# Layer norms of the finished tokens moved from the ends of VectorE's lists to their middle, their roots from VectorE to GpSimd

## Chip, core and metric

One core of one Trainium2 chip. The metric is the device time of one execution in microseconds, the median over the runs; lower is better.

## The reference

A gated cross-attention layer followed by a mixture of experts. x is 8 batches of 256 tokens of 256 values, the context 8 batches of 1601 rows of 128.

```python
x = x + tanh(g_xattn[0]) * xattn(layernorm(x), ctx)   # 16 heads of 128, RMS norms of q and k
x = x + tanh(g_ffn[0]) * ffn(layernorm(x))            # top 1 of 8 experts, and a shared one
def layernorm(x, eps=1e-5): return (x - mean(x)) / sqrt(var(x) + eps)
```

The second layernorm, ahead of the experts, is what the change is about: it needs each token's value after all 16 heads have been added.

## The kernel before

Numbers are split in two fp16 halves (hi and lo), and each product is three matmuls (lines 352 to 354). The tokens of a batch are two tiles of 128 (QT = 2, NT = 16 tiles in all). The attention runs over 8 batches times 16 heads, one "period" per head, and every engine has a written list of steps for a period (lines 107 to 109); a slot {i} is filled with work for the next batch's keys, of which the last batch has none. Steps of up to six heads are in flight in one period.

VectorE's list for head h: T0 to T3 take the four parts of the scores out of three PSUM banks, multiply them with the keys' inverse norms and take the maximum (`scaled`, line 1461; T0 and T1 belong to the first token tile, T2 and T3 to the second, and odd parts share the middle bank with even ones). O is ot_lo of head h-3 (line 1495). D is a reciprocal, M0 and M1 are the softmax's bias (line 1475), L is pq_lo of the second tile of head h-1 (line 1490), E and F are the low halves of q and of q times the keys' weights, A adds head h-3 to the tokens (`add_head`, line 1500), W takes the query's mean square in even heads. F waits for ScalarE's qp_hi.

TensorE's list: S2 to S7 and N0, N1 are the eight score products (N0 and N1 those of the next head), Q and U query products, D0 to D12 the product of probabilities and context for head h-2, V its projection for head h-3. A score product waits until VectorE has taken out what stood in its bank: N1 waits for T3 of the head before, S3 for T0.

GpSimd's list for a head (line 740): `low_half` (line 676), pq_lo of the first token tile, which waits for ScalarE's pq_hi; a small multiplication; in even heads `query_norms`, a root of 11 chained steps (`root`, line 367); and in batches 0 to 6 the splitting of the experts' weights. SyncE (line 540) issues the transposes of pq_hi and pq_lo into pt_hi and pt_lo, one queue in order, and the load of rk_bcast, the keys' inverse norms. At the end of the last batch it also loads the router's and the shared expert's weights.

The finished tokens: at the end of VectorE's list in the last batch stands `last_batch(h)` (line 1510). Heads 4 to 10 have two `bn_stats` each, for tiles 0 to 13 (those of batches 0 to 6). Head 11 has 14 `bn_aggr`, the addition of epsilon and a root of 11 chained steps on VectorE (`token_rsqrt` with `rsqrt`, line 356). Heads 12 to 15 have 4, 4, 4 and 2 `token_norm` (line 1429), each 128x256 fp32 from x_all to xn2 in SBUF. The last batch's own two tiles are normalized after the attention (`last_tokens`, line 1565). TensorE's `token_t` (line 874) transposes the normalized tiles after the last batch and waits for them in pairs.

```python
if 4 <= h < 11:
    ln_stat(range(per * (h - 4), min(per * (h - 3), NT - QT)))
elif h == 11:
    ln_aggregate(range(NT - QT))
    dve.wait_ge(ln_aggr, NT - QT)
    token_rsqrt(0, NT - QT)
elif 12 <= h < 16:
    for t in range(4 * (h - 12), min(4 * (h - 11), NT - QT)):
        token_norm(t)
```

Of the kernel before, what the change touches and what calls it, by code (L numbers as in the profile page):

```python
# [28 lines left out]
ALU = mybir.AluOpType  # L29
# [5 lines left out]
EPS = 1e-5  # L35
# [45 lines left out]
def flamingo_layer(nc, x, ctx, g_xattn, g_ffn, Wq, Wk, Wv, Wo, gq, gk,  # L81
                   router_w, gate_up, down, sh_gate, sh_up, sh_down, out):
    B, SQ, DM = x.shape
    KV, DC = ctx.shape[1], ctx.shape[2]
    D = gq.shape[0]
    H = Wq.shape[1] // D
    QT, KT = SQ // P, DM // P
    NT = B * QT
# [5 lines left out]
    E, _, F2 = gate_up.shape  # L94
# [11 lines left out]

    PE_STEPS = "S2 {0} Q S3 V D0 D1 S4 D2 D3 {1} D4 S5 D5 D6 D7 P S6 {2} D8 D9 S7 D10 U {3} D11 D12 N0 N1 {4}"
    ACT_STEPS = "O A1 {0} H1 E {1} A0 F {2} H0 {3} {4}"
    DVE_STEPS = "T0 O D T1 {0} M0 L E T2 {1} F A T3 {2} M1 W {3} {4}"
    RING = [["", "C0", "", "", ""]] + [["K0", "K1", "K2", "K3", ""] for _ in range(12)] + [[""] * 5 for _ in range(3)]  # L110
    for c, h, slot in ((1, 4, 2), (2, 8, 1), (3, 11, 2)):
        RING[h][slot] = f"C{c} " + RING[h][slot]
# [33 lines left out]
    for n in range(3):  # L146
        for slot in range(5):
            for step in ([""] * 5, SECOND_KEYS, RING[2])[n][slot].split():
                kind, i = step[0], int(step[1:])
                EARLY_SLOTS[n][slot].append((1, "C", i) if kind == "C" else (1, "K", n - 1, i))  # L150
    EARLY = []
    for use in lead + [use for n in EARLY_SLOTS for slot in EARLY_SLOTS[n] for use in slot]:
        b, kind = use[:2]
# [8 lines left out]
    with top:  # L162
        def sem(name):
            return top.enter_context(nc.semaphore(name))
# [147 lines left out]
            "score_ps", "score_used", "bias_ready", "exp_done", "p_hi_done", "p_lo0_done",  # L312
            "p_lo1_done", "pv_done", "ot_hi_done", "ot_lo_done", "vo_done", "head_added"))
        pt_ld = [[sem(f"pt_landed{u}{t}") for t in range(QT)] for u in range(2)]
        f_lg_early = sem("f_lg_early")
        f_small, f_w0, f_w1, f_xn, f_tp, f_thi, f_tlo, f_rt, f_rtc, f_lg, f_lgc, f_sel, f_sel2 = map(sem, (
            "f_small", "f_w0", "f_w1", "f_xn", "f_tp", "f_thi", "f_tlo", "f_rt", "f_rtc", "f_lg",
            "f_lgc", "f_sel", "f_sel2"))
# [64 lines left out]
        def at(b, h, d):  # L383

            return (b + (h + d) // H if (h + d) // H else b), (h + d) % H
# [10 lines left out]
        def is_batch(b, n):  # L396
            return type(b) is int and b == n
# [209 lines left out]
        def _(pool):  # L607
# [93 lines left out]
            def token_roots(b):  # L701
                pool.wait_ge(ln_v, b * 1 + 1)
                pool.sem_inc(paced_pool, 1)
                chain = Chain(pool, ln_root, b * ROOT_STEPS, carrier=paced_pool)
                v, y, t = (lnx[:, parity(b), i, :] for i in range(3))
                root(pool, chain, v, y, t, y).then_inc(ln_ready, 1)

            def query_norms(b, h):
# [4 lines left out]
                v, y, t = (rs3[:, i, :].rearrange("p (t h) -> p t h", t=QT) for i in range(3))  # L713
                root(pool, chain, v, y, t, rq[:, :, heads]).then_inc(rq_ready, 1)

            def gated(b, h):
                n, u = b * H + h, h % 2
                pool.wait_ge(s_rd, n + 1)
                pool.sem_inc(paced_pool, 1)
                pool.tensor_tensor(rden[:, u, :], rden[:, u, :], g1[:, 0:1].broadcast_to([P, QT]), ALU.mult  # L720
                                   ).then_inc(s_gated, 1)
# [18 lines left out]
            def period(b, h):  # L740
                if there(b, h):
                    low_half(b, h)
                if there(b, h, -2):
                    gated(*at(b, h, -2))
                if h % 2 == 0 and there(b, h, 2):
                    query_norms(*at(b, h, 2))
                if h in SPLIT_AT and prepares(b + 1):
                    ctx_low(b + 1, list(SPLIT_AT).index(h), h)
                if chunk_of(b, h):
                    split_weights(*chunk_of(b, h)[0])  # L750
                if chunk_of(b, h + 1):
                    which, parts = chunk_of(b, h + 1)
                    load_weights(*parts, *which[1:])
                if h == ROOTS_AT and prepares(b + 1):
                    token_roots(b + 1)
                for part in range(2):
                    if prepares(b + 1) and h == KEY_NORMS_AT[part]:
                        key_norms(b + 1, part)
                if is_batch(b, -1) and h == H - 3:
                    for i, k in enumerate(SPLIT_AT):  # L760
                        ctx_low(0, i, k)
                    split_wq(1)
                if is_batch(b, 0) and h == 0:
                    key_norms(0, 1)
# [21 lines left out]
        def _(pe):  # L786
# [87 lines left out]
            def token_t(g, ps):  # L874

                if g == 0:
                    pe.wait_ge(s_scd, B * H * 4 + 2)
                    router_t()
                pe.wait_ge(f_xn, 2 * g + 2)
                pe.wait_ge(f_tlo, g + 3)  # L880
                for i in range(2):
                    for k in range(KT):
                        m = pe.transpose(ps[:, (i * KT + k) * P:(i * KT + k + 1) * P],
                                         xn2[:, 2 * g + i, k * P:(k + 1) * P], ident[:, :])
                m.then_inc(f_tp, 1)
# [442 lines left out]
        def _(dve):  # L1328
# [71 lines left out]
            def ln_stat(tiles):  # L1400
                for t in tiles:
                    dve.bn_stats(stats[:, t, :], x_all[:, t, :]).then_inc(ln_stats, 1)

            def ln_aggregate(tiles):
                for t in tiles:
                    dve.wait_ge(ln_stats, t + 1)
                    dve.bn_aggr(mv[:, t, :], stats[:, t, :]).then_inc(ln_aggr, 1)
# [12 lines left out]
            setup(dve.tensor_scalar(g1[:, :], gates[:, 2:3], P_SCALE, None, ALU.mult))  # L1420

            to_norm = Chain(dve, ln_chain)

            def token_rsqrt(first, last):
                v, y, w = (lnr[:, i, first:last] for i in range(3))
                to_norm(dve.tensor_scalar(v, mv[:, first:last, 1], EPS, None, ALU.add))
                rsqrt(dve, to_norm, v, y, w)

            def token_norm(t):
                one = ds(t, 1)  # L1430
                dve.tensor_scalar(xn2[:, one, :], x_all[:, one, :], mv[:, one, 0:1], lnr[:, 1, one],
                                  ALU.subtract, ALU.mult).then_inc(f_xn, 1)
# [12 lines left out]
            def query_means(b, h):  # L1445
                g = b * (H // 2) + h // 2
                dve.wait_ge(rq_ps, 2 * g + 4)
                dve.wait_ge(rq_ready, g + 1)
                dve.sem_inc(paced_dve, 1)
                dve.tensor_scalar(rs3[:, 0, :], SUM_PS, D * EPS, None, ALU.add).then_inc(rq_mean, 1)  # L1450
# [56 lines left out]
                                                 op0=ALU.mult, op1=ALU.add)  # L1507
                m.then_inc(s_acc, 1)

            def last_batch(h):  # L1510

                per = -(-(NT - QT) // 7)
                if 4 <= h < 11:
                    ln_stat(range(per * (h - 4), min(per * (h - 3), NT - QT)))
                elif h == 11:
                    ln_aggregate(range(NT - QT))
                    dve.wait_ge(ln_aggr, NT - QT)
                    token_rsqrt(0, NT - QT)
                elif 12 <= h < 16:
                    for t in range(4 * (h - 12), min(4 * (h - 11), NT - QT)):  # L1520
                        token_norm(t)

            def period(b, h):
                for step in filled(DVE_STEPS, b, h):
                    kind, i = step[0], int(step[1:] or 0)
                    if kind == "T" and there(b, h):
                        scaled(b, h, i)
                    elif kind == "M" and there(b, h):
                        bias(b, h, i)
                    elif kind == "D" and there(b, h, -2):  # L1530
                        denominators(*at(b, h, -2))
                    elif kind == "A" and there(b, h, -3):
                        add_head(*at(b, h, -3))
                    elif kind == "L" and there(b, h, -1):
                        low_half(*at(b, h, -1))
                    elif kind == "O" and there(b, h, -3):
                        out_rest(*at(b, h, -3))
                    elif kind == "E" and there(b, h, 3):
                        query_rest(*at(b, h, 3))
                    elif kind == "F" and there(b, h, 2):  # L1540
                        query_by_keys_rest(*at(b, h, 2))
                    elif kind == "W" and h % 2 == 0 and there(b, h, 2):
                        query_means(*at(b, h, 2))
                    elif kind == "Z":
                        ring(EARLY[i])
                    elif kind in "CKJX":
                        ring(use_of(b + 1, kind, h, i))
                if h == STATS_AT and prepares(b + 1):
                    tokens_stats(b + 1)
                if h == NORM_AT and prepares(b + 1):  # L1550
                    tokens_norm(b + 1)
                if is_batch(b, -1) and h < H - 1:
                    value_out_rest(*((0, 4) if h == H - 3 else (4, 8)))
                if is_batch(b, B - 1):
                    last_batch(h)
                if is_batch(b, B) and h < 2:
                    if h == 0:
                        router_split()
                    for g in TOKENS_T[h]:
                        token_lo(g, TOKEN_BANKS[g % 2])  # L1560
                    if h == 1:
                        mid(0, 0)
# [178 lines left out]
```

## Time and profile before

| what | us |
|---|---|
| median of 3 runs | 1978.55 (1975.59 to 1984.06) |
| the profiled execution | 1977.69 |
| its span, first to last instruction | 1975.6 |
| TensorE busy | 1862.8 (94%) |
| VectorE busy | 1482.1 (75%) |
| ScalarE busy | 1356.4 (69%) |
| GpSimd busy | 1011.1 (51%) |

Of the chain of work that ended last, 79% is TensorE's and 8% VectorE's. The last batch's periods run from about 1562.6 to 1747 us. All rows are of the profiled execution and give microseconds from the start of its span. Idle time in brackets is what the engine waited just before the instruction, and for whom.

### The profile page before, as it was taken

What the parts mean: (1) busy time and instruction counts of PE and PEld (TensorE: products, weight loads), DVE (VectorE), ACT (ScalarE), POOL (GpSimd) and SP (SyncE); (2) the same over time, 40 slices, a digit from 0 to 9 for tenths busy, and PEclk for the clock granted to TensorE, in tenths of its full rate; (3) what the DMA queues carried; (4) which work ended last, traced back from release to release, by engine and by line L of the source; (5) the groups of instructions that cost most, each with busy time, mean ns of one, the idle gap of its engine ahead of it and who ended that gap; (6) DMA issues with size and microseconds to landing.
All of it is one profiled execution on the core that took longest, in us unless ns stands there. A gap on an engine that the chain in (4) does not pass through costs nothing.

```text
span 1975.6 us, 41324 instructions
## 1 busy us (share of the span) xinstructions
PE 1862.8 (94%) x13346; PEld 1298.4 (66%) x13346; DVE 1482.1 (75%) x3275; ACT 1356.4 (69%) x1970; POOL 1011.1 (51%) x1544
## 2 busy tenths in 40 slices
PE   6899999999999999999999999999999999788998
PEld 3467667766766676666676776667666777565565
DVE  5778878887788878887888787787788778855334
ACT  5677777777777777777777777777777777543332
POOL 3356654666457644675467545664566544313003
PEclk9999999999999999999999999999999999989999
DMA  5599999999999999999999999989998999967113
GB/s 187 147 185 240 211 208 215 227 229 203 215 221 225 200 229 206 227 211 226 211 226 224 208 217 217 213 193 224 210 226 180 209 245 233 206 140 292 46 57 96
DMA packets 929520, 399.29 MB, mean 202 GB/s; under 512 B 874769, under 2 KB 902561, under 8 KB 928161
## 3 DMA queue, kind: packets, MB, share of 16 engines
q1 hardware_dynamic: 919136, 364.18, 88.2%
q0 software_dynamic: 10176, 32.51, 5.7%
q8 instruction: 110, 1.80, 0.4%
q14 instruction: 98, 0.79, 0.1%
HBM read 153.30 MB, written 25.20 MB: 90 GB/s over the span
## 4 chain that ended last, share of the span: by engine, by line
PE 79%; DVE 8%; issue 4%; POOL 4%; ACT 3%; DMA 1%; SPq 1%; DVEq 0%; POOLq 0%; ACTq 0%
PE bank L352 17%; PE bank L353 16%; PE bank L354 16%; PE score_banks L352 9%; PE score_banks L354 8%; PE score_banks L353 8%; DVE sp L1472 3%; POOL pq_lo L680 3%; PE bank L908 1%; ACT pq_hi L1214 1%; DVE ht_lo L1657 1%; DMA pt_lo<-pq_lo 1%; SPq L511 1%; PE bank L1047 1%; PE bank L849 0%
## 5 line engine op out<-in xcount | busy, mean ns | idle before, releaser
L1472 DVE CUSTOM_DVE_ANT_0 sp<-score_banks,rk_bcast 128x802 f32<-128x802 f32 (+1 forms) x512 | 507.0, 990 | 251.7 <-PE score_banks L354 232.0
L680 POOL TENSOR_TENSOR pq_lo<-sp,pq_hi 128x1601 f16<-128x1601 f32 x128 | 414.2, 3236 | 533.5 <-ACT pq_hi L1214 533.5
L352 PE MATMUL bank<-pt_hi,ctx_hi 128*128 128x256 f16 (+1 forms) x1664 | 455.1, 273 | 12.0 <-issue 11.9
L353 PE MATMUL bank<-pt_lo,ctx_hi 128*128 128x256 f16 (+1 forms) x1664 | 454.8, 273 | 0.0
L354 PE MATMUL bank<-pt_hi,ctx_lo 128*128 128x256 f16 (+1 forms) x1664 | 454.7, 273 | 0.0
L1207 ACT ACTIVATE sp<-sp,nbias,rq 128x1601 f32<-128x1601 f32 x256 | 439.6, 1717 | 17.9 <-DVE nbias L1482 16.9
L1214 ACT ACTIVATE pq_hi<-sp 128x1601 f16<-128x1601 f32 x256 | 393.4, 1537 | 58.6 <-DMA pt_lo<-pq_lo 55.9
L1156 ACT ACTIVATE k_sq<-bank 128x512 f32<-128x512 f32 (+1 forms) x416 | 247.9, 597 | 266.7 <-PE bank L354 239.4
L352 PE MATMUL score_banks<-ctxt_hi,qp_hi 128*128 128x401 f16 (+1 forms) x1024 | 343.6, 336 | 29.6 <-DVE mx L1472 29.6
L353 PE MATMUL score_banks<-ctxt_lo,qp_hi 128*128 128x401 f16 (+1 forms) x1024 | 342.2, 334 | 0.0
L354 PE MATMUL score_banks<-ctxt_hi,qp_lo 128*128 128x401 f16 (+1 forms) x1024 | 342.1, 334 | 0.0
L1388 DVE TENSOR_REDUCE ssc<-k_sq 128x4 f32<-128x512 f32 (+1 forms) x416 | 279.1, 679 | 16.3 <-ACT k_sq L1156 15.8
L1493 DVE TENSOR_TENSOR pq_lo<-sp,pq_hi 128x1601 f16<-128x1601 f32 x128 | 241.6, 1888 | 17.6 <-ACT pq_hi L1214 17.0
L352 PEld LDWEIGHTS bank<-pt_hi,ctx_hi 128*128 128x128 f16 (+1 forms) x1664 | 166.3, 100 | 87.9 <-issue 17.2
L353 PEld LDWEIGHTS bank<-pt_lo,ctx_hi 128*128 128x128 f16 (+1 forms) x1664 | 163.2, 98 | 70.7 <-issue 0.3
L352 PE MATMUL bank<-wk_hi,ctxt_hi 128*128 128x512 f16 (+1 forms) x416 | 160.0, 385 | 24.3 <-DVE ctxt_lo L1394 14.4
L354 PEld LDWEIGHTS bank<-pt_hi,ctx_lo 128*128 128x128 f16 (+1 forms) x1664 | 163.0, 98 | 19.9
L353 PE MATMUL bank<-wk_lo,ctxt_hi 128*128 128x512 f16 (+1 forms) x416 | 159.6, 384 | 0.0
L354 PE MATMUL bank<-wk_hi,ctxt_lo 128*128 128x512 f16 (+1 forms) x416 | 159.3, 383 | 0.0
L354 PEld LDWEIGHTS score_banks<-ctxt_hi,qp_lo 128*128 128x128 f16 x1024 | 100.1, 98 | 75.2 <-issue 1.3
L352 PEld LDWEIGHTS score_banks<-ctxt_hi,qp_hi 128*128 128x128 f16 x1024 | 99.9, 98 | 75.0 <-DVE mx L1472 47.1
L353 PEld LDWEIGHTS score_banks<-ctxt_lo,qp_hi 128*128 128x128 f16 x1024 | 100.7, 98 | 27.1 <-issue 0.4
(274 smaller groups left out, 3158.9 us busy)
## 6 DMA issues: line engine op xcount, KB each, us to landing
rk_bcast<-keys_inverse_norms SPq DMA_DIRECT2D x128, 800.5 KB, 5.6
split_weights<-w POOLq DMA_DIRECT2D x54, 256.0 KB, 5.7
w<-split_weights SPq DMA_DIRECT2D x8, 1536.0 KB, 17.4
w_f<-_L_ffn_gate_up_proj_dram POOLq DMA_DIRECT2D x32, 256.0 KB, 6.2
ctx_f<-in_ctx_dram SPq DMA_DIRECT2D x8, 768.0 KB
pt_hi<-pq_hi SPq DMA_TRANSPOSE x256, 5.7
pt_lo<-pq_lo SPq DMA_TRANSPOSE x256, 5.1
w_f<-in_L_ffn_down_proj_dram POOLq DMA_DIRECT2D x16, 256.0 KB, 6.8
```

The source lines that it names most:

```text
L352: pe.matmul(ps, lhs[0], rhs[0], start=start, stop=False)
L353: pe.matmul(ps, lhs[0], rhs[1], start=False, stop=False)
L354: return pe.matmul(ps, lhs[1], rhs[0], start=False, stop=stop)
L511: sp.dma_start_transpose(pt_lo[:, u, q, :, :], pq_lo[q][:, :]).then_inc(pt_ld[u][q], 16)
L680: pool.tensor_tensor(pq_lo[0][:, 0:KV], SP[u][0][:, :], pq_hi[0][:, 0:KV], ALU.subtract).then_inc(s_lo0, 1)
L908: m = pe.matmul(SUM_PS[:, 2 * t + u:2 * t + u + 1], q_sq[:, u, t * P:(t + 1) * P], one_col[:, 0:1], start=True, stop=True)
L1156: act.activation(k_sq[0:r, square_of(u), :], ps[0:r, :], ACT.Square).then_inc(k_free[u.bank], 1)
L1207: act.activation(SP[u][q][:, :], SP[u][q][:, :], ACT.Exp, bias=nbias[:, q:q + 1], scale=rq[:, q, h:h + 1], accum_out=psum_p[:, u, q:q + 1] ...
L1214: act.activation(pq_hi[q][:, 0:KV], SP[u][q][:, :], ACT.Copy).then_inc(s_hi, 1)
L1388: dve.tensor_reduce(ssk[0:r, t, i * 4:(i + 1) * 4], k_sq[0:r, square_of(u), :].rearrange("p (h d) -> p h d", h=4), X, ALU.add).then_inc(kn ...
L1472: dve.tensor_tensor_reduce(two(SP[u][q]), ps, two(RK[u]), 1.0, NEG, ALU.mult, ALU.max, mx2[:, q, j % 2:j % 2 + 1]).then_inc(s_scd, 1)
L1493: dve.tensor_tensor(pq_lo[1][:, 0:KV], SP[u][1][:, :], pq_hi[1][:, 0:KV], ALU.subtract).then_inc(s_lo1, 1)
```

## The change

A step Y is put into VectorE's list between A and T3; `last_batch` goes. In batches 1 to 6 and in the last one Y calls `finished_tokens`. The two tiles that the batch before finished get their `bn_stats` in head 14 and their `bn_aggr` in head 15, in the last batch in heads 3 and 4. In head 5 of the last batch VectorE adds epsilon to 14 variances; GpSimd, at the end of its own head 5, takes the root with the 11 steps of `root`; VectorE waits for it in head 6, and heads 6 to 12 have two `token_norm` each, tiles 2 to 13 and then 0 and 1. TensorE waits for all 14 norms before the first transpose of tokens. The norm of the next batch's tokens ahead of the attention (`tokens_stats`, `tokens_norm`) and `last_tokens` stay where they are.

```diff
-    DVE_STEPS = "T0 O D T1 {0} M0 L E T2 {1} F A T3 {2} M1 W {3} {4}"
+    DVE_STEPS = "T0 O D T1 {0} M0 L E T2 {1} F A Y T3 {2} M1 W {3} {4}"
...
+            def finished_roots():
+                pool.wait_ge(f_var, 1)
+                v, y, t = (lnr[:, i, 0:NT - QT] for i in range(3))
+                root(pool, Chain(pool, f_root_chain), v, y, t, y).then_inc(f_root, 1)
...
                 if h == ROOTS_AT and prepares(b + 1):
                     token_roots(b + 1)
+                if is_batch(b, B - 1) and h == 5:
+                    finished_roots()
...
-                pe.wait_ge(f_xn, 2 * g + 2)
+                pe.wait_ge(f_xn, NT - QT if g < NT // 2 - 1 else NT)
...
+            NORM_ORDER = [*range(2, NT - QT), 0, 1]
...
-            def last_batch(h):
-
-                per = -(-(NT - QT) // 7)
-                if 4 <= h < 11:
-                    ln_stat(range(per * (h - 4), min(per * (h - 3), NT - QT)))
-                elif h == 11:
-                    ln_aggregate(range(NT - QT))
+            def finished_tokens(b, h):
+
+                done = range((b - 1) * QT, b * QT)
+                if h == (14 if b < B - 1 else 3):
+                    ln_stat(done)
+                if h == (15 if b < B - 1 else 4):
+                    ln_aggregate(done)
+                if b == B - 1 and h == 5:
                     dve.wait_ge(ln_aggr, NT - QT)
-                    token_rsqrt(0, NT - QT)
-                elif 12 <= h < 16:
-                    for t in range(4 * (h - 12), min(4 * (h - 11), NT - QT)):
+                    dve.tensor_scalar(lnr[:, 0, 0:NT - QT], mv[:, 0:NT - QT, 1], EPS, None, ALU.add).then_inc(f_var, 1)
+                if b == B - 1 and h == 6:
+                    dve.wait_ge(f_root, 1)
+                if b == B - 1 and 6 <= h < 14:
+                    for t in NORM_ORDER[2 * (h - 6):2 * (h - 5)]:
                         token_norm(t)
+
+            def between_scores(b, h):
+                if 1 <= b < B:
+                    finished_tokens(b, h)
...
+                    elif kind == "Y":
+                        between_scores(b, h)
...
-                if is_batch(b, B - 1):
-                    last_batch(h)
```

## Rows read from the trace of the kernel before

**Rows 1.** Stretches: heads 1-10, 11, 12, 13, 14; us, busy PE PEld DVE ACT POOL, PEclk, DMA share, GB/s.

```profile
1574.10:1682.93 108.83, 105.69 (x823) 78.65 (x821) 88.75 (x210) 78.76 (x101) 52.41 (x76) 1.00 1.15 235
1682.93:1697.12 14.19, 11.30 (x89) 8.37 (x87) 12.16 (x46) 10.73 (x15) 8.24 (x15) 1.00 1.16 233
1697.12:1711.17 14.05, 11.18 (x76) 7.91 (x76) 11.41 (x25) 6.82 (x8) 3.86 (x4) 0.88 0.86 161
1711.17:1723.87 12.70, 9.50 (x72) 6.95 (x72) 11.06 (x24) 7.37 (x9) 5.24 (x11) 1.00 0.92 201
1723.87:1736.07 12.20, 10.77 (x69) 7.38 (x69) 8.86 (x22) 5.13 (x6) 3.38 (x2) 0.86 0.98 183
```

**Rows 2.** TensorE's waits (total, times, longest), first from 1682.93, then heads 1 to 10.

```profile
PE score_banks L352 <- DVE mx L1472: 11.4, 5, 3.7
PE bank L352 <- DVE ot_lo L1497: 2.8, 1, 2.8
...
PE score_banks L352 <- DVE mx L1472: 1.9, 10, 0.3
PE bank L352 <- issue: 1.2, 2, 0.9
```

**Rows 3.** Timeline of VectorE: the norms at the ends of heads 12, 14, 15.

```profile
1708.22 3.02 DVE L1431 TENSOR_SCALAR xn<-x_all,mv,lnr 128x256 f32<-128x256 f32 x4
...
1734.78 1.37 DVE L1431 TENSOR_SCALAR xn<-x_all,mv,lnr 128x256 f32<-128x256 f32 x4
...
1745.38 1.82 DVE L1431 TENSOR_SCALAR xn<-x_all,mv,lnr 128x256 f32<-128x256 f32 x2
```

**Rows 4.** Timeline of GpSimd: pq_lo in heads 9 and 12.

```profile
1669.73 3.24 POOL L680 TENSOR_TENSOR pq_lo<-sp,pq_hi 128x1601 f16<-128x1601 f32 x1 [1.65 <-ACT pq_hi L1214]
...
1706.90 3.23 POOL L680 TENSOR_TENSOR pq_lo<-sp,pq_hi 128x1601 f16<-128x1601 f32 x1 [12.16 <-ACT pq_hi L1214]
```

**Rows 5.** Head 15: SyncE's last issue, median us to landing, TensorE's first product of it.

```profile
1755.22 1.48 SPq L511 DMA_TRANSPOSE pt_lo<-pq_lo  x1
...
pt_lo<-pq_lo SPq DMA_TRANSPOSE x4, 4.3
...
1760.37 0.27 PE L352 MATMUL bank<-pt_hi,ctx_hi 128*128 128x256 f16 x1
```

**Rows 6.** Timeline of VectorE in head 9: F, A, T3, statistics, next T0.

```profile
1668.16 0.42 DVE L1458 TENSOR_TENSOR qp_lo<-bank,qp_hi 128x256 f16<-128x256 f32 x1 [0.46 <-ACT qp_hi L1201]
1668.50 0.87 DVE L1506 SCALAR_TENSOR_TENSOR x_all<-bank,rden,x_all 128x256 f32<-128x256 f32 x2
1669.50 0.99 DVE L1472 CUSTOM_DVE_ANT_0 sp<-score_banks,rk_bcast 128x800 f32<-128x800 f32 x1
...
1670.93 0.74 DVE L1402 BATCH_NORM_STATS2 stats<-x_all 128x6 f32<-128x256 f32 x2
1671.97 0.99 DVE L1472 CUSTOM_DVE_ANT_0 sp<-score_banks,rk_bcast 128x802 f32<-128x802 f32 x1 [0.30 <-PE score_banks L354]
```

**Rows 7.** Timeline of TensorE in the same stretch: N1, and S3 of head 10.

```profile
1671.01 0.34 PE L352 MATMUL score_banks<-ctxt_hi,qp_hi 128*128 128x401 f16 x1
...
1673.03 0.34 PE L352 MATMUL score_banks<-ctxt_hi,qp_hi 128*128 128x400 f16 x1 [0.18 <-DVE mx L1472]
```

**Rows 8.** Timeline of VectorE: T3 in head 14 of batch 3.

```profile
910.70 0.99 DVE L1472 CUSTOM_DVE_ANT_0 sp<-score_banks,rk_bcast 128x800 f32<-128x800 f32 x1 [0.63 <-PE score_banks L354]
```

**Rows 9.** Timeline of GpSimd: first and last of the root's 11 steps, head 5.

```profile
1618.58 0.19 POOL L369 TENSOR_SCALAR rs<-rs 128x4 int32<-128x4 int32 x1
...
1623.95 0.20 POOL L379 TENSOR_TENSOR rq<-rs 128x4 f32<-128x4 f32 x1 [0.18 <-POOL rs L378]
```

**Rows 10.** Timeline at the kernel's start: VectorE's norms of batch 0, GpSimd's splitting of weights.

```profile
24.28 3.18 DVE L1376 TENSOR_SCALAR xn<-x_all,xmv,lnx 128x256 f32<-128x256 f32 x2 [1.91 <-POOL lnx L379]
...
24.07 1.04 POOL L641 CAST wq_hi<-rk_bcast 128x1024 f16<-128x1024 f32 x1
25.19 2.12 POOL L643 TENSOR_TENSOR wq_lo<-rk_bcast,wq_hi 128x1024 f16<-128x1024 f32 x1
```

More of the change, by code:

```diff
@@ L314, in flamingo_layer @@
         pt_ld = [[sem(f"pt_landed{u}{t}") for t in range(QT)] for u in range(2)]
-        f_lg_early = sem("f_lg_early")
+        f_lg_early, f_var, f_root, f_root_chain = map(sem, ("f_lg_early", "f_variance", "f_root", "f_root_chain"))
         f_small, f_w0, f_w1, f_xn, f_tp, f_thi, f_tlo, f_rt, f_rtc, f_lg, f_lgc, f_sel, f_sel2 = map(sem, (
```

## The prediction

> **What bounds the kernel now.** I read the busy times by stretch first. Through heads 1 to 10 of the last batch the distance from one head to the next is 108.83 / 10 = 10.88 us, with TensorE busy for 105.69 of it; heads 11 to 14 take 14.19, 14.05, 12.70 and 12.20 [rows 1]. The heads do the same or less work, so 53.14 us stand where about 42 would do. The waits of TensorE say for whom: in heads 1 to 10 it waits 1.9 us in ten times for the last use of a score bank, from head 11 on 11.4 us in five, and once 2.8 us for ot_lo [rows 2]. All are VectorE's. Its granted clock is also 0.88 in head 12 and 0.86 in head 14, after the long waits, and 1.00 in the plain heads [rows 1]: about 0.12 x 14.05 = 1.7 us and 0.14 x 12.20 = 1.7 us.
>
> What VectorE does there is the work that the change moves. At the end of head 12's list four norms take 3.02 us, at the end of head 14's the same four take 1.37, and two at the end of head 15's take 1.82 [rows 3]. The difference is GpSimd: its pq_lo ran from 1706.90 to 1710.13 [rows 4], and the norms that began at 1708.22 got going only then. So a norm (fp32, from SBUF to SBUF) doesn't run beside that GpSimd operation.
>
> **The change, part by part.** The norms and statistics are the same instructions in another place; only the root changes engine.
>
> Removed from the ends of lists. Head 11: aggregates, root and the wait on GpSimd. At the plain distance it gives 14.19 - 10.88 = 3.31 us. Head 12: 14.05 - 10.88 = 3.17, clock included, since the 3.7 us wait ahead of it goes. Head 13: TensorE is busy 9.50 us against 10.57 in a plain head [rows 1]; with the plain idle time that bounds its own length between 9.81 and 10.88. I take 10.5, since the missing query product stood just ahead of a wait and gives little: 12.70 - 10.5 = 2.2. Head 14 lacks one more product; 10.2: 12.20 - 10.2 = 2.0. Together 10.7 us, 53.14 to 42.45. With plain heads of 10.7 instead of 10.88 it would be 0.7 more; with heads of 11.2 about 1.3 less.
>
> The end of head 15. Two norms of 1.82 us stand ahead of ot_lo, for which TensorE waits 2.8 us [rows 2, 3]. They go, but what comes next is late: the last transpose of head 15 is issued at 1755.22, such a one lands 4.3 us later, so at 1759.5, and TensorE takes up that head at 1760.37 [rows 5]. That leaves 0.9 us to gain, and the transposes of head 15 queue behind the router's weights as before. If the queue is fuller at that point than now, since the heads before it come closer together, 1 to 2 us are lost, a guess from the 0.9 of the longest such wait in a plain head [rows 2] taken once or twice. I take 0.3, bounds -1.7 to +1.5 (some of the router's load being early too).
>
> Added in the middle. In a plain head (head 9) add_head ends at 1669.37 and the scores of T3 start at 1669.50 and end at 1670.50 [rows 6]. TensorE needs T3 for the second bank of the next head, at 1671.01, and starts 0.06 after a release (T0 starts 1671.97, ends 1672.97, and the next score starts 1673.03) [rows 6, 7]. So T3 may come 1671.01 - 0.06 - 1670.50 = 0.45 us late. Back-to-back instructions overlap by 0.08, and T3 starts 0.13 after add_head only because its scores come then; four free norms last 1.37 [rows 3], so they follow each other by 0.32 and two last 0.72. So T3 starts at 1669.37 - 0.16 + 0.72 = 1669.93 to 1670.0, 0.43 to 0.5 late. That is the whole slack: cost 0 to 0.05 us per head, 0 to 0.4 in the eight heads (3 and 6 to 12). If those overlaps fail it is 0.25 each, 2.0 in all. At the end of the list the slack was 0.30 + 0.66 = 0.96 (T0 waits 0.30 after 0.74 of statistics [rows 6]), so the middle is the tighter place, not the roomier. M1 after T3 still ends before T0 can start. The statistics leaving heads 4 to 10 give back little (0 to 0.4). I take 0.1 net gain for both together.
>
> Batches 1 to 6, head 14: T3 waits 0.63 us for its scores, because the norms' transposes delay TensorE [rows 8]; two statistics of 0.74 fit into it and the slack of 0.45. Head 15: aggregates of some 0.3 fit in 0.45. Cost 0, at most 0.2 in six batches, 1.2.
>
> The root on GpSimd. Eleven chained steps of four elements last from 1618.58 to 1624.15, 5.6 us with one step held up by VectorE [rows 9]. Fourteen wide elements should cost the same or a little more, 5.6 to 6. It starts after head 5's pq_lo and gating, so some 1.3 us into head 6 (in head 9 pq_lo ended at 1672.97, 1.0 after the next T0 [rows 4, 6]), and ends some 7 us into it; the norms ask 2.7 us before the next T0, at 8. Slack 1 us; cost 0, at worst 1. Behind VectorE's wait for the root stand T3 and all that follows of the list, and TensorE waits for T3; behind the root on GpSimd stands head 6's pq_lo, which starts at 8.5. Adding epsilon on VectorE is one instruction of 0.2. SyncE gets nothing, but its pt_lo waits for pq_lo, see below.
>
> The lock. pq_lo starts at 1669.73, 0.36 us after add_head ends; head 12 shows the same (the norms ask, 1706.90) [rows 6, 4]. The first norm would start 0.08 before add_head's end and the second 0.32 later, 0.12 ahead of pq_lo. If VectorE holds what they share, pq_lo starts 0.3 late; SyncE's queue then gets pt_lo 0.3 late, in a stretch where two waits ahead of a product with pt_hi already cost 1.2 us in ten heads [rows 2]. Price 0 to 0.3 x 7 = 2.1; I take 0, as pt_lo has one head of time. But at the start of the kernel two norms in a row took 3.18 us: GpSimd's wq_lo, starting at 25.19 when the first of them was about to end, ran to 27.31, and the second norm ended at 24.28 + 3.18 = 27.46 [rows 10]. GpSimd slipped in between them. I keep VectorE first, for its 0.12, and give the other order a chance below. The Trainium skill (SBUF — State Buffer, "Who interferes with whom") says that the shared pair of ports is an exclusive lock, and that whichever instruction starts first has it to its end; by that rule the second norm wins by 0.12 us and the sum stands at 1967.4, while an order as at the start-up would give 1989.0. The start-up rows agree with the full block, but not with a norm that holds the lock from its recorded start.
>
> **Sum.** 10.7 + 0.3 + 0.1 = 11.1 us off. Against the profiled execution's 1977.69 that is 1966.6; the median of the runs lies 0.86 above it, so 1967.4. The main case's own range is 1963.5 to 1971.5 (11.1 + 3.9, 11.1 - 4.1).
>
> **Rivals.**
> 1. GpSimd's pq_lo goes ahead of the second norm in heads 6 to 12. pq_lo then ends 0.36 + 3.23 = 3.59 us after add_head, the norm 0.15 later as at the start-up, and T3 starts 0.08 before that, so 3.66 - 0.13 = 3.53 late; less 0.45 that is 3.1 us of waiting per head, 21.6 in seven, and waits of this length were followed by the half clock. 1967.4 + 21.6 = 1989.0, up to 1997. It decides at a margin of 0.12 us. For: the start-up row. Against: there the first norm ended some 0.15 after wq_hi (24.07 + 1.04), so at 25.26, and wq_lo came 0.07 earlier [rows 10]; here the first norm ends 0.32 after add_head and pq_lo comes 0.04 later. In one or two heads only: 1970.6 to 1974.
> 2. The transposes bound it. The last heads now run at full pace, and what VectorE cost comes back as waits for pt_lo: heads 11 to 14 at about 11.8 (one slip of 0.9 in each) give 53.14 - 47.2 = 5.9, and head 15 loses 0.7: 1978.55 - 5.2 = 1973.3. For: the two slips above. Against: in ten plain heads only two slipped.
> 3. The middle is simply too tight (0.25 in eight heads, the root 1 late): 11.1 - 3 = 8.1, 1970.4.
> 4. It doesn't move the end: the tail is set by something else, 1978.5. Against: TensorE's waits in heads 11 to 15 lie on the one chain that every later part follows.
>
> **How the numbers follow.** Main case 0.60, rival 1 in all heads 0.13, in a few 0.03, rival 2 0.14, rival 3 0.07, rival 4 0.03. A measurement of this kernel can tell about 0.5% (9.9 us) from no change, so faster means below 1968.7. Of the main case some 0.50 lies below it, 0.10 above; a mild form of rivals 2 and 3 adds 0.02. Faster 0.52, same 0.35, slower 0.13. The range takes in the main case and rivals 2 and 3: 1962.5 to 1975.
>
> **What would show it.** Right: heads 11 to 14 at 10.5 to 11 us each; no TensorE wait above 0.4 us for a score bank in heads 3 to 12; clock 1.00 until head 15; norm pairs of 0.7 us in the middle, pq_lo then at 3.5 instead of 3.23; the root done before head 6's norms ask; pq_lo of head 15 still setting the start of its product. Wrong: norm pairs of 3.9 us with T3 behind them (rival 1), waits before pt_hi products (rival 2), or heads 6 to 12 longer by 0.25 each (rival 3).

## The result, and the profile after

The changed kernel took 1960.1 us (median of 4 runs, 1956.73 to 1962.88), the kernel before 1977.07 beside it: ratio 0.9913, 95% interval 0.9888 to 0.9938. That is 17.0 us off, where 11.1 were forecast: the direction was right, the size too small, and 1960.1 lies below the forecast range of 1962.5 to 1975. Four more times on other occasions it gave 0.9917, 0.9918, 0.9915 and 0.9927.

The profiled execution took 1956.73 us. The busy time by stretch first (columns as in [rows 1]): heads 1 to 10, 11, 12, 13, 14 of the last batch.

```profile
1566.16:1674.33 108.17, 105.59 (x822) 78.28 (x820) 87.79 (x210) 78.16 (x101) 56.55 (x87) 1.00 1.19 236
1674.33:1685.02 10.69, 10.51 (x84) 7.85 (x82) 8.88 (x21) 7.92 (x11) 7.11 (x14) 1.00 1.15 247
1685.02:1695.72 10.70, 10.52 (x84) 7.75 (x81) 9.01 (x23) 7.91 (x11) 3.52 (x3) 1.00 1.12 235
1695.72:1706.43 10.71, 9.65 (x74) 6.87 (x72) 8.09 (x19) 7.31 (x9) 7.02 (x14) 1.00 1.15 224
1706.43:1716.43 10.00, 9.16 (x71) 6.65 (x69) 7.67 (x18) 6.82 (x8) 2.61 (x3) 1.00 1.11 218
```

Heads 11 to 14 take 42.1 us instead of 53.14 [rows 1], all at clock 1.00, and the plain heads with the norms in them are no longer than before. The waits of TensorE (total, times, longest), heads 11 to the last add, then heads 1 to 10, answer to [rows 2]:

```profile
PE bank L352 <- issue: 4.3, 3, 2.8
PE score_banks L352 <- DVE mx L1480: 2.9, 5, 0.8
...
PE bank L352 <- DVE ot_lo L1505: 1.1, 1, 1.1
...
PE score_banks L352 <- DVE mx L1480: 2.2, 10, 0.5
PE bank L352 <- issue: 0.2, 1, 0.2
```

11.4 us of waiting for score banks that VectorE had yet to empty have become 2.9, and 2.8 us for its ot_lo have become 1.1. New is 4.3 us for "issue" (TensorE waited for nothing that the profile shows), 4.1 of it behind the start of head 15, 2.8 at once. VectorE's timeline of head 8, where the norms now are (compare [rows 6]), and GpSimd's (compare [rows 4]):

```profile
1649.19 0.87 DVE L1514 SCALAR_TENSOR_TENSOR x_all<-bank,rden,x_all 128x256 f32<-128x256 f32 x2
1649.97 0.73 DVE L1439 TENSOR_SCALAR xn<-x_all,mv,lnr 128x256 f32<-128x256 f32 x2
1650.62 0.98 DVE L1480 CUSTOM_DVE_ANT_0 sp<-score_banks,rk_bcast 128x800 f32<-128x800 f32 x1
...
1652.66 0.99 DVE L1480 CUSTOM_DVE_ANT_0 sp<-score_banks,rk_bcast 128x802 f32<-128x802 f32 x1 [0.42 <-PE score_banks L354]
```

```profile
1650.42 3.38 POOL L680 TENSOR_TENSOR pq_lo<-sp,pq_hi 128x1601 f16<-128x1601 f32 x1 [7.17 <-ACT pq_hi L1221]
```

Two norms take 0.73 us, T3 follows at once, and T0 still waits 0.42 us for its scores: the pair is hidden. pq_lo starts 0.13 us behind the second norm and takes 3.38 instead of 3.24, so it is GpSimd that pays, 0.14. The root on GpSimd, its first and its held step and the last, and VectorE's first norm:

```profile
1622.10 0.22 POOL L369 TENSOR_SCALAR lnr<-lnr 128x14 int32<-128x14 int32 x1
...
1624.20 1.66 POOL L376 TENSOR_SCALAR lnr<-lnr 128x14 f32<-128x14 f32 x1
...
1626.61 0.22 POOL L379 TENSOR_TENSOR lnr<-lnr 128x14 f32<-128x14 f32 x1
```

```profile
1628.59 0.73 DVE L1439 TENSOR_SCALAR xn<-x_all,mv,lnr 128x256 f32<-128x256 f32 x2
```

It ends at 1626.83, 1.8 us before it is asked for. The step held for 1.66 us ran beside VectorE's own pq_lo (1623.95 to 1625.80). Last, the end of the batch: SyncE's queue, and TensorE's first product of head 15 (compare [rows 5]).

```profile
1725.06 0.90 SPq L569 DMA_DIRECT2D rw_in<-in_L_ffn_router_w_dram  x1
1726.02 0.35 SPq L571 DMA_DIRECT2D wsh<-split_weights  x1
1726.73 3.71 SPq L505 DMA_TRANSPOSE pt_hi<-pq_hi  x1
1730.56 4.99 SPq L511 DMA_TRANSPOSE pt_lo<-pq_lo  x1
1735.66 1.48 SPq L505 DMA_TRANSPOSE pt_hi<-pq_hi  x1
1737.25 1.93 SPq L511 DMA_TRANSPOSE pt_lo<-pq_lo  x1
```

```profile
1741.73 0.27 PE L352 MATMUL bank<-pt_hi,ctx_hi 128*128 128x256 f16 x1 [2.79 <-issue]
```

Two transposes that take 1.5 to 1.9 us to issue elsewhere take 3.71 and 4.99 behind the load of wsh, and TensorE waits 2.79 us. In the kernel before the same load already stood ahead of the same transposes:

```profile
1743.80 0.35 SPq L571 DMA_DIRECT2D wsh<-split_weights  x1
1744.92 3.46 SPq L505 DMA_TRANSPOSE pt_hi<-pq_hi  x1
1748.49 3.34 SPq L511 DMA_TRANSPOSE pt_lo<-pq_lo  x1
1751.95 3.17 SPq L505 DMA_TRANSPOSE pt_hi<-pq_hi  x1
```

What changed is the distance. The last transpose was issued 19.15 us behind VectorE's first score column of head 15 (1755.22 [rows 5] and 1736.07), and is issued 20.82 us behind it now (1737.25 and 1716.43): the heads before it got shorter, the queue's work did not.

**Where the time went.** Three executions of the kernel before and five of the changed one were profiled. By VectorE's first score column of each head, in us:

| stretch | before, each | after, each | mean difference | forecast |
|---|---|---|---|---|
| start to the last batch | 1562.6, 1566.4, 1570.4 | 1554.8, 1554.7, 1562.3, 1553.8, 1569.1 | -7.5 | 0 |
| its heads 0 to 10 | 120.3, 120.8, 119.1 | 119.6, 122.7, 119.0, 121.0, 119.0 | +0.2 | -0.1 |
| heads 11 to 14 | 53.1, 56.9, 53.5 | 42.1, 42.0, 42.2, 41.7, 42.2 | -12.5 | -10.7 |
| head 15 to the last add | 38.05 three times | 39.05, 38.64, 38.84, 39.80, 38.38 | +0.9 | -0.3 |
| last add to the end | 201.4, 201.1, 201.5 | 199.5, 201.0, 201.5, 201.2, 200.8 | -0.5 | 0 |

From the last batch on that is 11.9 us, against 11.1 forecast. The rest lies ahead of it, where both kernels scatter by 8 to 15 us from one execution to the next. Of the 7.5 us there, 1.8 lie ahead of batch 1, where the two kernels do the same work. The profiled executions are 19.4 us apart in the mean, the medians of the runs 17.0.

### The profile page after: what moved, and what is told of

It reads as the page before. It is cut to its first block, busy times and chain, and to the rows that moved or that the text cites. A ratio compares the mean times of both kernels' runs of the same rounds, so it can differ in the third digit from the quotient of the medians.

```text
span 1955.0 us, 41324 instructions
## 1 busy us (share of the span) xinstructions
PE 1853.3 (95%) x13346; PEld 1294.0 (66%) x13346; DVE 1472.9 (75%) x3264; ACT 1355.7 (69%) x1970; POOL 1016.2 (52%) x1555
## 4 chain that ended last, share of the span: by engine, by line
PE 79%; DVE 6%; issue 4%; POOL 4%; ACT 2%; SPq 2%; DMA 1%; DVEq 0%; POOLq 0%; ACTq 0%
PE bank L352 17%; PE bank L353 16%; PE bank L354 16%; PE score_banks L352 9%; PE score_banks L354 9%; PE score_banks L353 8%; POOL pq_lo L680 3%; DVE sp L1480 3%; PE bank L915 2%; SPq L511 1%; ACT pq_hi L1221 1%; DMA rk_bcast<-keys_inverse_norms 1%; DVE ht_lo L1672 1%; SPq L505 1%; PE bank L856 1%
## 5 line engine op out<-in xcount | busy, mean ns | idle before, releaser
L352 PE MATMUL bank<-pt_hi,ctx_hi 128*128 128x256 f16 (+1 forms) x1664 | 453.5, 273 | 11.1 <-issue 10.6
L354 PEld LDWEIGHTS bank<-pt_hi,ctx_lo 128*128 128x128 f16 (+1 forms) x1664 | 162.4, 98 | 19.4
```

Source lines behind the costliest of these rows:

```text
L352: pe.matmul(ps, lhs[0], rhs[0], start=start, stop=False)
L354: return pe.matmul(ps, lhs[1], rhs[0], start=False, stop=stop)
```

## The experiments

Ratios are to the kernel before on the same chip, with 95% intervals.

**The kernel before again** (e1), unchanged: 0.9988 [0.9972, 1.0004].

> The kernel before, a second trace of it. The changed kernel's trace is 20.6 us shorter than the first one of before: 11.0 us in heads 11 to 14 of the last batch, 1.9 after the attention, 0.8 in heads 0 to 10, -1.0 in the drain, and 7.8 us in batches 0 to 6, where one batch (the sixth) took 216.0 us instead of about 210.5 and had two stretches of half clock. Theory A (the 7.8 us are chance of an execution): in this trace batches 0 to 6 differ from the first trace by several us, in other batches, with heads 11 to 14 of the last batch again at 53.1 us together. Theory B (the change shortens batches 1 to 6): batches 0 to 6 end at about 1562 us again, the last batch's first head within 1 us of 1562.6.

Heads 11 to 14 took 56.9 us here instead of 53.1, with three half-clock windows (stretches in which the granted clock is 0.5) in them, one of them twice as long, instead of two. The price of the waits that the change removes isn't one number.

**The changed kernel again** (e2): 0.9917 [0.9894, 0.994].

> The changed kernel, a second trace and five rounds. Theory A (chance in batches 0 to 6, 12.7 us from the last batch on): 12 to 14 us below before, ratio 0.9935, and the last batch's first head begins some us later than 1554.8. Theory B: ratio 0.990 to 0.991 and the last batch's first head at 1555 again.

The last batch began at 1554.7 us, as theory B said, but in three later profiles of this kernel at 1562.3, 1553.8 and 1569.1.

**The finished tokens' work at the end of the list** (e3).

```
-    DVE_STEPS = "T0 O D T1 {0} M0 L E T2 {1} F A Y T3 {2} M1 W {3} {4}"
+    DVE_STEPS = "T0 O D T1 {0} M0 L E T2 {1} F A T3 {2} M1 W {3} {4} Y"
```

> Changed kernel with the step Y at the end of VectorE's list instead of its middle; all else stays, two norms in each of heads 6 to 12. Theory (GpSimd's pq_lo blocks a norm that asks while it runs): the norms ask about 1.3 us after pq_lo has begun, the first of a pair takes 2 to 2.2 us instead of 0.4, T0 comes 1.5 us late in each of seven heads and about 1.3 late in head 5: heads 5 to 12 at 12.0 to 12.3 us, 11 to 13 us slower than the changed kernel, so no faster than before or hardly. Rival (only the number of norms in a head counts, not the place): the same time as the changed kernel within 1 us, since the end of the list has more slack (0.96 us) than the middle (0.45).

0.9986 [0.9969, 1.0003], 1974.31 us, 12.9 above the changed kernel. Heads 5 to 12 took 12.06 us each (head 5 12.23), and a pair of norms 2.38 instead of 0.73. As expected, the place is what matters, not the spreading.

**A gap between the two norms of a pair** (e4), two VectorE steps of 0.1 us.

```
     for i, t in enumerate(NORM_ORDER[2 * (h - 6):2 * (h - 5)]):
+        if i == 1:
+            for k in range(2):
+                dve.tensor_reduce(lnr[:, 2, k:k + 1], mv[:, 2 * k:2 * k + 2, 1], X, ALU.max)
```

> Changed kernel with two small maxima (two values each, to an unused scratch) between the two norms of a pair, which puts the second norm's start some 0.2 us behind the first's end, after pq_lo's start. Theory (whoever starts first holds what both need, and 0.13 us decide): pq_lo goes ahead, the second norm of each pair takes about 3.4 us, TensorE waits 3.1 us in each of seven heads: 22 us slower than the changed kernel, up to 29 with half clock after the waits. Rival (VectorE wins in any order near that): pq_lo waits again, cost 0.2 us in seven heads, below 2 us.

1.0045 [1.0018, 1.0071], 1985.02 us: 23.6 above the changed kernel. VectorE in head 7, and GpSimd:

```profile
1649.03 0.40 DVE L1439 TENSOR_SCALAR xn<-x_all,mv,lnr 128x256 f32<-128x256 f32 x1
1649.35 0.21 DVE L1534 TENSOR_REDUCE lnr<-mv 128x1 f32<-128x2 f32 x2
1649.48 3.37 DVE L1439 TENSOR_SCALAR xn<-x_all,mv,lnr 128x256 f32<-128x256 f32 x1
1652.77 0.98 DVE L1480 CUSTOM_DVE_ANT_0 sp<-score_banks,rk_bcast 128x800 f32<-128x800 f32 x1
```

```profile
1649.48 3.22 POOL L680 TENSOR_TENSOR pq_lo<-sp,pq_hi 128x1601 f16<-128x1601 f32 x1 [5.88 <-ACT pq_hi L1221]
```

This is rival 1 of the prediction, with its price: heads 6 to 12 took 13.75 to 16.2 us, 1985 against the 1989 worked out. The order flips somewhere between the two distances seen. In the changed kernel the second norm's recorded start is 131 to 133 ns ahead of pq_lo's in all seven heads, and it takes 0.41 us; here it is 4 to 6 ns ahead in all seven, and takes 3.37. At the kernel's start [rows 10] the second norm is recorded 14 ns ahead of wq_lo and takes 2.28. Back-to-back records of VectorE overlap by some 80 ns, so the end of its instruction just before the norm tells more than the norm's own start: where the norm won, that end lies 45 to 51 ns ahead of pq_lo's start; where it lost, 77 to 81 ns behind it here and 65 ns behind wq_lo's at the kernel's start.

**The norms cut short** (e13): the kernel before, with its fourteen norms at the list ends cut to 16 of 256 columns.

```
-        token_norm(t)
+        token_norm(t, slice(0, 16))
...
     ln_stat(range(per * (h - 4), min(per * (h - 3), NT - QT)))
+    to_norm(dve.memset(xn2[:, per * (h - 4):min(per * (h - 3), NT - QT), :], 0.0))
```

> The kernel before with the fourteen norms of finished tokens cut to 16 of their columns, so that their price can be read; the other columns are set to zero, two tiles a head, behind the statistics of heads 4 to 10. This leaves out the norms, so the routing behind the last batch is of other numbers, and only the last batch is compared. If the long norms at the ends of the lists were the whole cost, heads 12 to 14 fall from 14.05, 12.70, 12.20 us to TensorE's 10.0 to 10.7 each, as in the changed kernel, and only head 11, with the root's steps on VectorE, stays at 12 to 14.2: sum 43.5 to 46 us instead of 53 to 57. Rival (heads 11 to 15 are held by GpSimd and the transposes, whatever VectorE does): heads 12 to 14 stay above 11.5 us each.

The expectation failed, and this is the clearest reading of the study: 0.9992 [0.997, 1.0013], heads 11 to 14 still 14.22, 14.87, 13.86, 11.77. GpSimd's pq_lo and VectorE's four short norms in head 12, then the norms in head 13 (pq_lo there 1716.47 to 1719.70):

```profile
1702.57 3.23 POOL L680 TENSOR_TENSOR pq_lo<-sp,pq_hi 128x1601 f16<-128x1601 f32 x1 [13.45 <-ACT pq_hi L1214]
```

```profile
1703.89 2.56 DVE L1431 TENSOR_SCALAR xn<-x_all,mv,lnr 128x16 f32<-128x16 f32 x4
...
1717.93 2.39 DVE L1431 TENSOR_SCALAR xn<-x_all,mv,lnr 128x16 f32<-128x16 f32 x4 [0.18 <-issue]
```

A sixteenth of the columns saved 0.46 us of the 3.02 of [rows 3]. What costs is that the first norm can't end before pq_lo does, however short it is. The whole time says less than these heads: the zeroing of the other columns made heads 4 to 10 some 0.5 us longer each, heads 0 to 10 together 123.0 us instead of 119.1 to 120.8.

**The root on VectorE in head 5's middle** (e12).

```
-    dve.tensor_scalar(lnr[:, 0, 0:NT - QT], mv[:, 0:NT - QT, 1], EPS, None, ALU.add).then_inc(f_var, 1)
-if b == B - 1 and h == 6:
-    dve.wait_ge(f_root, 1)
+    token_rsqrt(0, NT - QT)
...
-if is_batch(b, B - 1) and h == 5:
-    finished_roots()
```

> The changed kernel with the root of the variances on VectorE, in the middle of head 5, GpSimd's part taken away. The six steps of the root took 5.37 us on GpSimd in a slack of 7 us that nobody waited for. If placing it on GpSimd was worth what VectorE would have paid (nine small steps, about 1.7 us, in a head with some 0.45 us of slack), head 5 takes 11.9 to 12.7 us instead of 10.69 and the time is 1 to 2 us above the changed kernel's. Rival (a small step of VectorE in the middle is held by GpSimd's pq_lo too, as one of 1661 ns was on GpSimd): head 5 at 14 to 15 us, time 3.5 to 5 us above.

0.9977 [0.9954, 1.0], 1971.32 us: 10.7 above the changed kernel on the same chip, more than either theory. VectorE, the step before and after pq_lo's start at 1619.57 (it ended at 1622.79):

```profile
1619.48 0.17 DVE L363 SCALAR_TENSOR_TENSOR lnr<-lnr 128x14 f32<-128x14 f32 x1
1619.69 3.12 DVE L361 TENSOR_TENSOR lnr<-lnr 128x14 f32<-128x14 f32 x1
1622.85 0.17 DVE L362 SCALAR_TENSOR_TENSOR lnr<-lnr 128x14 f32<-128x14 f32 x1
```

The rival has the mechanism right and the size too small: a step of 14 elements a partition was held 3.12 us, and head 5 took 16.51 us. Its profile shows 5.8 us lost in that head, with a half-clock window (1625.2), and 1.1 in the head before; the other 4 of the median aren't explained by one execution. The root's place on GpSimd, which the prediction treated as a detail at cost 0, is a condition of most of the gain.

**Head 15's transposes and the load ahead of them** (e8, e9, e11). e8 loads the shared expert's down columns after the transposes, e9 and e11 (the same kernel, on two chips) the up columns too, with their product one period later. The later loads have a semaphore of their own, for which the products wait.

```
-    sp.dma_start(wsh[:, :, :].rearrange("p s c -> p (s c)"), w16_rows[:, E, :]).then_inc(f_w0, 16)
+    load_shared(slice(0, KT * F2), f_w0)              # e8; e9: for each k, slice(k * F2, k * F2 + FF)
...
+    if is_batch(b, B) and h == 0:                     # behind turn_hi and turn_lo of head 15
+        load_shared(slice(KT * F2, WC), f_wlate)      # e9: up columns, then down columns
```

> The changed kernel with the load of the shared expert's weights in two: gate and up columns at its old place, the down columns after the second transposes of head 15. If the transposes of head 15 are late (TensorE waits 2.79 us for them in the changed kernel's trace) because the one load of 7 us stands ahead of them on SP's queue, two thirds of it stand there now: the transposes land 1.5 to 2.3 us earlier, TensorE's wait falls to about 0.5 to 1.3 us, and the time is 1.5 to 2.3 us below the changed kernel's: 1958 to 1959. Rival (they are late because their source, VectorE's or ScalarE's part of head 15, is late): wait and time unchanged, 1960 to 1961.

> The changed kernel with the gate columns alone loaded ahead of the transposes of head 15 (in two pieces), up and down columns after them, and the product with the up columns moved one period on, in front of the early logits. First theory (queue ahead of the transposes): a third of the load is left ahead of them, TensorE's wait of 2.79 us goes to about zero, the last add of the last batch comes 2 to 2.8 us earlier against its first score of head 15, time 1957 to 1958. Rival (two more issues and a later up product): the product waits for its weights by 1 to 3 us in the next period, time 1960 to 1963.

> The kernel with the shared expert's weights in parts again, beside the changed kernel: if the load ahead of head 15's transposes cost 3 us there, the last add comes 36 us behind the first score column of head 15 (35.94 in its first profile, 39.05 and 38.64 in the changed kernel's), and the median is 1.5 to 3.5 us below the changed kernel's. Rival (the gain in the last batch is given back by the later product with the up columns): the median within 1 us of the changed kernel's.

From head 15's first score column to the last add: 37.97 us (e8), 35.94 (e9), 35.54 (e11), against 38.4 to 39.8 in the changed kernel. SyncE's two transposes behind the smaller load in e9, and TensorE's first product of head 15:

```profile
1724.37 1.31 SPq L578 DMA_DIRECT2D wsh<-split_weights  x2
1725.88 2.25 SPq L505 DMA_TRANSPOSE pt_hi<-pq_hi  x1
1728.25 3.26 SPq L511 DMA_TRANSPOSE pt_lo<-pq_lo  x1
```

```profile
1737.68 0.27 PE L352 MATMUL bank<-pt_hi,ctx_hi 128*128 128x256 f16 x1 [1.09 <-issue]
```

Ahead of this product TensorE waits 2.3 to 2.8 us in the five profiles of the changed kernel, 1.8 in e8, 1.1 in e9 and 0.7 in e11, so the cause of the new wait is shown: it shrinks with the load ahead, though not to the 0.5 to 1.3 (e8) and zero (e9) expected. The whole time says less: e8 0.9929 [0.9911, 0.9948], e9 0.9932 [0.9906, 0.9957], e11 0.991 [0.9877, 0.9943], and e11's median of 1960.78 is the changed kernel's 1960.58 on that chip. The rival, that the later product gives the 3 us back, isn't seen in the profiles: from the last add to the end e9 and e11 took 201.0 and 201.1 us, as the changed kernel did. 3 us in the last batch are within what either median is uncertain by; a version that beats both kernels wasn't established.

> The changed kernel again, on the chip of the next three runs. Theory A (heads 11 to 14 give 11 to 15 us, depending on how many half-clock windows fall among the norms before; the rest of the gap between two executions is chance of windows in batches 0 to 6 and behind the last batch): ratio 0.991 to 0.994, heads 11 to 14 at 42.0 to 42.3 us, the last add 38.6 to 39.1 us behind the first score column of head 15. Theory B (batches 0 to 6 are themselves faster) is left with 0.988 to 0.990.

That was the changed kernel beside it (e10): 0.9918 [0.9896, 0.9941], heads 11 to 14 at 42.2.

**Are batches 1 to 6 faster, and by what?** e5 and e15 are the kernel before with its statistics alone moved to batches 1 to 6; e6 and e16 the changed kernel with all of them in the last batch's heads 0 to 3; e18 has those of batches 1 to 6 in heads 3 and 4. Their conditions:

```
+if 1 <= b < B - 1 and h == 14:                       # e5, e15; h == 15: ln_aggregate(done)
+    ln_stat(done)
...
+if b == B - 1 and h < 4:                              # e6, e16; the other two of a head at its list's end
+    ln_stat(range(4 * h, 4 * h + 2))
...
-if h == (14 if b < B - 1 else 3):                     # e18; the aggregates: h == 4
+if h == 3:
```

> The kernel before, with one part of the change alone: the statistics of each batch's two tokens' tiles are taken in heads 14 and 15 of the next batch (batches 1 to 6), the norms, their root and their scaling stay at the ends of the lists of heads 11 to 14 of the last batch. Theory A (the gain of batches 0 to 6 is chance of half-clock windows, and the moved statistics do nothing there): ratio to the kernel before 0.998 to 1.002, the last batch's first score column of VectorE starts between 1562 and 1567 us as in the two traces of the kernel before, and heads 11 to 14 stay at 53 to 57 us. Theory B (moving them to batches 1 to 6 is what makes those batches faster): the last batch starts near 1555 us, ratio 0.994 to 0.997. A gain of up to 1 us from heads 4 to 10 of the last batch, which lose their statistics, is in both.

> The changed kernel with all its statistics in heads 0 to 3 of the last batch, none in batches 1 to 6; norms in the middle of heads 6 to 13 as they are. Theory A: batches 0 to 6 as in the changed kernel or a little shorter (the last batch starts at 1554 to 1557 us, unless a half-clock window falls in), the last batch 1 to 3 us longer for four times .74 us in each of its first heads; time 1959 to 1963. Theory B (the statistics in batches 1 to 6 are what makes those faster): the last batch starts near 1563 us, time 1966 to 1971.

> The kernel before again, beside the next three. Its own ratio 0.998 to 1.002. Head times, for the part that differs between executions by chance: heads 11 to 14 of the last batch 53 to 57 us together, batches 1 to 6 at least 210 us each; under theory B (the statistics in batches 1 to 6 make these batches faster) batch 6 takes 211.3 us or more again, where the kernels with the statistics there took 209.9 to 211.2 in all but one of ten profiles.

> The kernel before with the statistics moved to heads 14 and 15 of the next batch, again. Theory A (no effect in batches 1 to 6): ratio 0.998 to 1.002 as the first time. Theory B (each of the six batches is some 0.4 to 1 us faster: the shortest ones took 209.1 to 209.5 us with the statistics in them and 209.8 to 210.1 without): ratio 0.997 to 0.9985, batch 6 at 210 to 211 us.

> The changed kernel with all statistics in heads 0 to 3 of the last batch, again. Theory A: within 1.5 us of the changed kernel's median in this call. Theory B: 3 to 5 us above it, batch 6 at 211.3 us or more.

> The changed kernel again, for the two above. Both theories: heads 11 to 14 of the last batch 42.0 to 42.3 us. Theory A: its distance to the kernel before is 12 to 14 us, what the last batch and the stretch behind it give. Theory B: 15 to 18 us.

> The changed kernel with the statistics of batches 1 to 6 in heads 3 and 4, as in its last batch, not in heads 14 and 15. If it is enough that they are in batches 1 to 6, anywhere, time and batch lengths as in the changed kernel (within 1.5 us of its median; batches 1 to 6 together 1260 to 1267 us, as in most of twelve profiles). If their place in heads 14 and 15 matters, batches 1 to 6 take 1267 us or more together, as in five of six profiles without them, and the median is 3 to 5 us above the changed kernel's. If it was chance all along, no difference either, and the changed kernel's own profiles scatter over both.

> The changed kernel again, beside the one above: ratio 0.991 to 0.992 as four times so far, batches 1 to 6 together 1260 to 1267 us; heads 11 to 14 of the last batch 42.0 to 42.3 us.

| run | median, us | ratio | start of last batch | batches 1 to 6 |
|---|---|---|---|---|
| e5 statistics alone | 1973.64 | 0.9997 [0.9978, 1.0016] | 1557.6 | 1264.6 |
| e15 the same | 1971.67 | 0.9987 [0.9967, 1.0007] | 1553.5 | 1261.0 |
| e6 none in 1 to 6 | 1964.9 | 0.9955 [0.9936, 0.9973] | 1569.7 | 1276.0 |
| e16 the same | 1964.72 | 0.9955 [0.9937, 0.9973] | 1559.5 | 1266.9 |
| e14 before | 1975.72 | 0.9994 [0.9978, 1.001] | 1570.4 | 1272.6 |
| e17 changed, beside e14 to e16 | 1958.72 | 0.9915 [0.9893, 0.9937] | 1553.8 | 1261.9 |
| e18 heads 3 and 4 | 1964.17 | 0.9947 [0.9922, 0.9972] | 1557.7 | 1264.9 |
| e19 changed, beside e18 | 1959.4 | 0.9927 [0.9902, 0.9953] | 1569.1 | 1274.6 |

The kinds of evidence disagree, and the expectations came in only in part (e17 is 17.0 us below the kernel before, as theory B said; e18 is 4.8 above e19, but with 1264.9 in batches 1 to 6 and not 1267 or more). Taking the statistics out of batches 1 to 6 of the changed kernel cost 6.0 us beside e17 (2.4 of it from the last batch on, by profiles), which speaks for a gain there. Putting them into those batches of the kernel before gained 0 and 4 us of median, neither apart from no change. All fourteen profiles with the statistics there took 1265.1 us in batches 1 to 6 in the mean (1259.8 to 1274.6), six without 1270.2 (1262.6 to 1276.0); the half clock came 9 times in the fourteen and 8 times in the six. Splitting the twenty profiles at random into fourteen and six gives a difference as large in 3 of 100 cases. e18's interval overlaps both sides, and e19's own profile took 1274.6. Head by head, the usual length hardly differs: head 14 takes 12.07 us in the median with and without the statistics, head 15 10.70 and 10.71. Adding up the medians of all 96 heads gives 1.8 us less with them, in small steps that repeat and lie elsewhere: head 2 of batch 3 took 12.92 or 12.93 in all fourteen and 13.27 or 13.28 in all six, head 3 12.92 and 12.63 in the median. The other 3 us lie in single long heads, some of them at half clock; whether their number is chance stays open. So a gain of 0 to 6 us stands there, its mechanism not found; what a VectorE step more in heads 14 and 15 could shorten isn't visible in any wait.

## Why the prediction was wrong in size

- **What bounds it, and heads 11 to 14**: right. 42.45 us were forecast, 42.1 in the mean measured; the forecast 10.88, 10.88, 10.5, 10.2 came as 10.69, 10.70, 10.71, 10.00. The term was sized too small by 0.35 on the execution that was read, and by 1.8 on the mean of three, as that execution had less half clock there than e1's (53.1 against 56.9 us).
- **The middle**: right. Norm pairs of 0.73 (0.72 forecast), plain heads no longer, pq_lo at 3.38 (3.5). The lock went the way taken, and e4 showed the other way at its price. What tells the cases apart is the comparison that the prediction made under rival 1, of the first norm's end with pq_lo's start: 0.04 us were read from the rows, 0.05 measured, and at the kernel's start it is the other way round. The Trainium skill (SBUF — State Buffer, "Who interferes with whom") gives the shared ports to whichever instruction issues first; by recorded starts the runs agree at a lead of 131 to 133 ns and not at leads of 4 to 6 and 14.
- **The root**: cost 0 as taken, slack 1.8 instead of 1. One step was held 1.66 us, as one between the two rows of [rows 9] was (1.70 from 1620.87).
- **The end of head 15**: the step "That leaves 0.9 us to gain" failed in sign: 0.3 was taken, and it costs 0.9, within the bounds given. It held the queue where it was in the kernel before. The bound on that side, "if the queue is fuller at that point than now", was the true mechanism: with heads 12 to 14 faster, the transposes behind wsh's load come 1.7 us later against head 15's first score column, and less load ahead of them shortens the wait (e8, e9, e11).
- **Batches 1 to 6**: "Cost 0, at most 0.2" is the step that decides. It bounded a loss and gave a gain no chance, and the stretch ahead of the last batch no scatter. These six batches were 5.8 us shorter in the mean of the profiles, the whole stretch up to the last batch 7.5. Of the medians' 17.0 us, less the 11.9 from the last batch on, 5.1 are left for it: part of it chance, of the clock too, part perhaps real. Which part is which stays open.
- **The range**, 1962.5 to 1975.0, missed by 2.4 us because it was built from costs of the last batch alone, with nothing for the scatter between executions of 8 to 15 us ahead of it. Forecast and result are 7.3 us apart: 5.9 of that is gain that wasn't forecast, and some 1.5 the starting point, 1978.55 then and 1977.07 beside the result. That the last batch came so near (11.9 for 11.1) is in part luck, as misses of 1.8 and 1.2 us there have opposite signs.
- No rival came true; rival 2's mechanism did, once, in head 15.

## What to carry to other kernels

Where GpSimd and VectorE share work from SBUF to SBUF, the place of a VectorE step against GpSimd's long one decides, not its length: a step of 16 columns behind it was held nearly as long as one of 256. Before moving work, look which of the two starts first and by how much, since 0.13 us held and a gap of 0.13 us cost 24 us. And where one engine speeds up ahead of a shared DMA queue, read what is queued ahead of the last transfers; and give the stretches that the change hardly touches a range of their own.

## What the runs showed that was not expected

- Recorded starts order the two engines down to a few ns but don't say who holds the ports: a norm recorded 4 to 6 ns ahead of pq_lo lost in seven heads of seven (3.37 us), one 131 to 133 ns ahead won in seven of seven (0.41 us). The recorded end of VectorE's instruction ahead of the norm told them apart: 45 to 51 ns ahead of pq_lo's start against 77 to 81 behind it.
- The blocked one isn't always VectorE: pq_lo took 3.38 us behind a norm instead of 3.24.
- The same load ahead of the same transposes cost TensorE nothing visible in the kernel before, and 2.8 us once the heads before it were faster.
- A step of 14 elements a partition on VectorE lost 2.95 us (3.12 instead of 0.17) when it met pq_lo, as much as a norm of 256 (3.37 instead of 0.40); on GpSimd one step of the root lost 1.44 (1.66 instead of 0.22).
